# Nine filter taps laid next to each other per position, and GpSimd adding them with a stride of nine words

## The chip, the core and the metric

The kernel runs on one core of a Trainium2 chip. A core has five engines that run their own instruction streams and meet at semaphores: TensorE (PE in the profile, its weight loads PEld), VectorE (DVE), ScalarE (ACT), GpSimd (POOL) and SyncE (SP), which here only starts DMAs. The metric is the device time of one execution in microseconds; lower is better.

## What is computed

The input is 8 images of 64 channels, 256 x 256, in fp32. Layer 0 is a group norm, a gate and an update by 1 x 1 convolutions, and a gated scan along the width and then the height. Layer 1 normalises, takes a 2-D Fourier transform, filters magnitude and phase with weights that it makes from the spectrum itself, transforms back, and ends in a small feed-forward network. The change touches only the filter:

```python
K2 = 9                                    # 3 x 3 taps
fgn_in = concatenate([mag, phase], axis=1)
h = gelu(conv2d(fgn_in, fgn1_w, fgn1_b, 'SAME', groups=C))
filters = conv2d(h, fgn2_w, fgn2_b, 'VALID')      # 2 * C * 9 channels
mag_f, phase_f = split(filters, 2, axis=1)
mag_f = softmax(mag_f.reshape(B, C, K2, Hf, Wf), axis=2)
phase_f = softmax(phase_f.reshape(B, C, K2, Hf, Wf), axis=2)
fm = sum(unfold_k(mag) * mag_f, axis=2)            # nine shifted copies, weighted
fp = sum(unfold_k(phase) * phase_f, axis=2)
fc = complex(fm * cos(fp), fm * sin(fp))
```

So for each position of each of 128 planes (64 magnitudes, 64 phases) there are nine logits, their softmax, and a weighted sum over the 3 x 3 neighbourhood.

## The kernel before

Six stages follow each other: group norm statistics, the gated scan, the forward spectrum, the dynamic filter, the inverse spectrum, the feed-forward network. The change lies in the fourth, `dynamic_filter`.

There the 128 planes of one image are the partitions. A plane is cut into 20 chunks of 1680 positions, so there are 160 chunks in all; a chunk is 10 tiles of 168 positions (`TILE`), so there are 1600 tiles. `T` numbers the tiles, and `t` is 0 or 1, the parity of the tile and the buffer that it uses. The instruction stream of each engine is a loop over three chunks. What each engine does for a tile, in the order of its own stream:

- **TensorE**: L990 (`weigh`) makes the 9 x 168 logits of the next tile, T + 1, in `df_ps_logit` (PSUM, three taps per bank, two buffers). It may start when ScalarE has read the logits of tile T - 1 out of that buffer. L1000 then subtracts the largest logit from all nine of tile T, by a matmul with minus the identity; it waits for `max_done` from VectorE. L981 (`convolve`) does half of a 3 x 3 convolution for a later chunk.
- **ScalarE**: L1037 takes Exp of the 1512 shifted logits and writes them as `df_terms` (two buffers). L1043 copies the rows of the plane around the tile into `df_ps_window`, once VectorE has finished the product of the tile before. On every second tile L1025 copies a result of the convolution. Once in a chunk each, behind an odd tile, come four groups of longer work: Ln and Exp over the sums (L1054, L1057), the Gelu between two table loads (L1031, L1079), Abs and a copy (L1061, L1062), and Sin between two table loads (L1067, L1069).
- **VectorE**: L1146 (`find_max`) finds the largest of the nine logits of tile T + 1 for each position. L1160 multiplies the nine terms of tile T with the nine shifted positions of the window into `df_products` (two buffers, so it waits until GpSimd is done with tile T - 2). L1164 sums the nine terms over the taps. Once in a chunk L1171 clamps the filtered phases.
- **GpSimd**: L1100, L1102, L1104 and L1107 add the nine products: four and four taps, then two and two, one and one, and the ninth tap (672, 336, 168 and 168 sums for each partition). Four times in a chunk one multiplication over 840 positions follows (L1118, L1120, L1124, L1126).

`df_terms` and `df_products` are laid out tap by tap, `[128, 9, 168]`: the nine values of one position lie 168 words apart, the 168 positions of one tap side by side. L1037, L1160, L1100 and L1107 walk along the positions with a step of one word. L1164 walks along the taps with a step of 168 words. The logits in PSUM have taps 168 words apart too, and L1146 reads them with that step.

Of the kernel before, what the change touches and what calls it, by code (L numbers as in the profile page):

```python
# [8 lines left out]
ALU = mybir.AluOpType  # L9
ACT = mybir.ActivationFunctionType  # L10
AX = mybir.AxisListType
# [4 lines left out]
P = 128  # L16
KW = S // 2 + 1
GROUPS = 8
TAPS = 9
# [3 lines left out]
TILE = 168  # L23
# [828 lines left out]
def dynamic_filter(nc, d_mp, n_images, cst, d_f):  # L852
# [3 lines left out]
    T3 = 3 * TILE  # L856
# [4 lines left out]
    with ExitStack() as stack:  # L861
# [6 lines left out]
        terms = [m.sb(f"df_terms{t}", [P, TAPS, TILE]) for t in range(2)]  # L868
        products = [m.sb(f"df_products{t}", [P, TAPS, TILE]) for t in range(2)]
# [28 lines left out]
        logits = lambda t: ps_logit[t][:, :, 0:T3]  # L898
# [27 lines left out]
        with nc.Block() as block:  # L926
# [88 lines left out]
            def _(act):  # L1015
# [17 lines left out]
                def tile_step(n, slot, it, t, steps_left):  # L1033
                    T = tile_of(n, it, t)
                    act.wait_ge(weight_summed, T + 1)
                    act.wait_ge(shifted, T + 1)
                    act.activation(terms[t][:, :, :].rearrange("p (b c) q -> p b (c q)", b=3), logits(t),  # L1037
                                   ACT.Exp).then_inc(exped, 1)

                    act.wait_ge(multiplied, T + 1)  # L1040
                    first = plane[:, slot * WIN + at(it, t):slot * WIN + at(it, t) + TILE]
                    rows = bass.AP(tensor=first.tensor, offset=first.offset, ap=[list(first.ap[0]), [PW, 3], [1, EDGE]])
                    act.activation(ps_window[:, 0:3 * EDGE].rearrange("p (r q) -> p r q", r=3), rows,  # L1043
                                   ACT.Copy).then_inc(windowed, 1)
                    if steps_left >= AHEAD and t:
                        copy_conv(n + (it + AHEAD) // STEPS, (it + AHEAD) % STEPS)
# [42 lines left out]
            def _(pool):  # L1089
# [5 lines left out]
                def tile_step(n, slot, it, t, steps_left):  # L1095
                    T = tile_of(n, it, t)
                    p = products[t]
# [33 lines left out]
            def _(dve):  # L1131
# [12 lines left out]
                def find_max(T, t):  # L1144
                    dve.wait_ge(logit_mm, T + 1)
                    dve.tensor_reduce(largest[t][:, :], logits(t).rearrange("p b (c q) -> p q b c", q=TILE),  # L1146
                                      AX.XY, ALU.max).then_inc(max_done, 1)

                def tile_step(n, slot, it, t, steps_left):
                    T = tile_of(n, it, t)  # L1150
                    if steps_left or not t:
# [3 lines left out]
                                     ap=[list(first.ap[0]), [EDGE, 3], [1, 3], [1, TILE]])  # L1155
# [4 lines left out]
                    dve.tensor_tensor(products[t][:, :, :].rearrange("p (a b) q -> p a b q", a=3),  # L1160
                                      w[:, :, :].rearrange("p (a b) q -> p a b q", a=3), window,
# [3 lines left out]
                                      w[:, :, :].rearrange("p k q -> p q k"), AX.X, ALU.add).then_inc(weight_summed, 1)  # L1165
# [456 lines left out]
```

## Time and profile before

| what | us |
|---|---|
| median of 3 runs | 21555.1 (21553.92 to 21559.85) |
| the profiled execution's own time | 21543.27 |
| its span, first to last instruction | 21541.5 |
| the filter stage in it, first to last L1000 | 10340 |

The page of the profile gives the busy time of each engine, then the span in 40 slices (a digit is the busy share in tenths; PEclk is the clock that TensorE was granted, in tenths of its full speed), then groups of instructions by line. The filter stage takes slices 14 to 32 or so. A timeline lists an engine's instructions in order; where it shows idle time in brackets, the name behind the arrow is what ended it, and "issue" is a wait for nothing that the profile shows. Matmul durations overlap, so the distance from start to start is the safer reading on every engine; on VectorE and GpSimd it is some 0.08 us less than a listed duration, or more by a semaphore wait.

### The profile page before, as it was taken

How to read it: one execution, taken by the hardware profiler on the slowest of the kernel's cores; microseconds unless marked ns; L12 is line 12 of the kernel's file. 1: busy time of each engine (PE TensorE's matmuls, PEld its weight loads, DVE VectorE, ACT ScalarE, POOL GpSimd, SP SyncE). 2: the span in 40 equal slices, each digit the busy share in tenths (PEclk: the TensorE clock that was granted, in tenths of full speed). 3: DMA queues.
4: the chain of work that ended last, by engine and by line, in shares of the span. 5: the costliest groups of instructions: out<-in, count | busy, mean ns of one | idle time of the engine just before them, and what ended most of it. 6: DMA issues, size and time to landing. Idle time of an engine off the chain costs nothing. (4 is left out here: it accounts for less than half of the span.)

```text
span 21541.5 us, 317583 instructions
## 1 busy us (share of the span) xinstructions
PE 17783.7 (83%) x107478; PEld 12894.1 (60%) x107478; DVE 16367.2 (76%) x14109; ACT 11883.1 (55%) x14268; POOL 9600.1 (45%) x8076
## 2 busy tenths in 40 slices
PE   1766666888888788888888888888888889999998
PEld 0333334777777666666666666666666679983333
DVE  7999996444444899999999999999999952224444
ACT  0666665555555555555555555555555532237776
POOL 0444442111111566666666666666666620002222
PEclk9888888999999888998998989998889989999999
DMA  7333333333333111111111111111111135544444
GB/s 265 135 131 130 134 129 106 79 79 79 79 79 77 34 30 31 29 30 30 29 30 31 29 29 31 29 31 30 29 29 32 29 88 150 151 155 185 182 181 171
DMA packets 986304, 1796.33 MB, mean 83 GB/s; under 512 B 47889, under 2 KB 837009, under 8 KB 878674
## 3 DMA queue, kind: packets, MB, share of 16 engines
q1 hardware_dynamic: 528722, 1109.94, 17.0%
q10 hardware_dynamic: 456704, 674.29, 10.5%
q8 instruction: 598, 9.80, 0.2%
q14 instruction: 280, 2.29, 0.0%
HBM read 970.85 MB, written 813.21 MB: 83 GB/s over the span
## 5 line engine op out<-in xcount | busy, mean ns | idle before, releaser
L990 PE MATMUL df_ps_logit<-df_hidden,df_filter_w 65*128 (+1 forms) x28800 | 4845.9, 326 | 931.9 <-ACT df_terms L1037 795.9
L990 PEld LDWEIGHTS df_ps_logit<-df_hidden,df_filter_w 65*128 65x128 f32 x28800 | 4403.9, 200 | 1423.5 <-issue 1419.9
L1164 DVE TENSOR_REDUCE df_sums<-df_terms 128x1512 f32 (+1 forms) x1600 | 4832.4, 3020 | 0.0
L1037 ACT ACTIVATE df_terms<-df_ps_logit 128x1512 f32<-128x1512 f32 x1600 | 2289.3, 1431 | 3970.3 <-PE df_ps_logit L1000 3956.9
L1100 POOL TENSOR_TENSOR df_partial<-df_products 128x672 f32<-128x672 f32 x1600 | 2592.4, 1620 | 2779.2 <-DVE df_products L1160 2779.2
L1160 DVE TENSOR_TENSOR df_products<-df_terms,df_ps_window 128x1512 f32<-128x1512 f32 x1600 | 2754.2, 1721 | 132.0 <-ACT df_ps_window L1043 90.5
L981 PE MATMUL df_ps_conv<-df_plane,df_conv_w 128*64 128x168 f32 x28800 | 2797.4, 346 | 59.9 <-DMA df_plane<-polar_scratch 55.8
L1146 DVE TENSOR_REDUCE df_largest<-df_ps_logit 128x168 bf16<-128x1512 f32 x1600 | 2759.4, 1725 | 72.8 <-PE df_ps_logit L990 67.5
L981 PEld LDWEIGHTS df_ps_conv<-df_plane,df_conv_w 128*64 128x64 f32 x28800 | 2170.1, 155 | 998.2 <-issue 887.3
L806 DVE COPY fs_mirrored<-fs_by_col 128x256 f32<-128x256 f32 x1024 | 719.1, 748 | 2040.7 <-ACT fs_by_col L718 2039.9
L1434 POOL TENSOR_TENSOR ff_x<-ff_y,ff_x 128x512 f32<-128x512 f32 x512 | 645.0, 1270 | 3375.3 <-DMA ff_x<-image_scratch 1840.3
L1000 PE MATMUL df_ps_logit<-df_largest,df_neg_identity 128*128 128x504 bf16 x4800 | 1557.2, 440 | 540.5 <-DVE df_largest L1146 537.8
L692 PE MATMUL fs_ps_spec<-fs_forward,fs_by_col 128*128 128x258 f32 x4096 | 1171.4, 436 | 475.6 <-issue 437.2
L1102 POOL TENSOR_TENSOR df_partial<-df_partial 128x336 f32<-128x336 f32 x1600 | 1439.3, 900 | 125.5
L692 PEld LDWEIGHTS fs_ps_spec<-fs_forward,fs_by_col 128*128 128x128 f32 x4096 | 871.2, 217 | 688.2 <-issue 488.9
L441 POOL TENSOR_TENSOR sc_feed<-sc_keep,sc_across 128x2048 f32<-128x2048 f32 x128 | 584.1, 4563 | 1479.6 <-DVE sc_across L508 1479.6
L786 POOL TENSOR_TENSOR fs_work_a<-fs_work_a,fs_work_b 128x2064 f32<-128x2064 f32 x64 | 290.7, 4542 | 1851.9 <-ACT fs_work_b L734 1851.9
L1107 POOL TENSOR_TENSOR df_sums<-df_partial,df_products 128x168 f32 (+1 forms) x1600 | 950.9, 594 | 301.0 <-POOL df_partial L1104 295.3
L1000 PEld LDWEIGHTS df_ps_logit<-df_largest,df_neg_identity 128*128 128x128 bf16 x4800 | 455.1, 107 | 1021.2 <-DVE df_largest L1146 713.0
L692 PE MATMUL fs_ps_spec<-fs_forward,fs_mirrored 128*128 128x258 f32 x4096 | 1050.0, 402 | 0.0
L447 POOL TENSOR_TENSOR sc_y<-sc_x,sc_down 128x1024 f32<-128x1024 f32 x256 | 725.4, 2855 | 720.2 <-DVE sc_down L518 720.2
L678 PE MATMUL fs_ps_col<-fs_forward,fs_x 128*128 128x258 f32 x4096 | 976.5, 381 | 49.3 <-DMA fs_x<-xn_scratch 49.3
(174 smaller groups left out, 30596.7 us busy)
## 6 DMA issues: line engine op xcount, KB each, us to landing
df_plane<-polar_scratch SPq DMA_DIRECT2D x320, 486.0 KB, 6.1
filtered_scratch<-df_turned SPq DMA_DIRECT2D x320, 420.0 KB, 4.5
st_x<-in_x SPq DMA_DIRECT2D x64, 2048.0 KB, 7.6
sc_x<-in_x SPq DMA_DIRECT2D x128, 1024.0 KB, 4.9
y_scratch<-sc_y ACTq DMA_DIRECT2D x128, 1024.0 KB, 3.9
xn_scratch<-sc_xn ACTq DMA_DIRECT2D x128, 1024.0 KB, 3.9
fs_x<-xn_scratch SPq DMA_DIRECT2D x256, 512.0 KB, 4.6
image_scratch<-is_image ACTq DMA_DIRECT2D x256, 512.0 KB, 3.6
```

The source lines that it names most:

```text
L678: ins = pe.matmul(ps_col[c % 2][:, wt, 0:2 * KW], x_in[c // LOAD][:, t, c % LOAD, wt * P:wt * P + P], forward[:, t, 0, :], start=(t == 0), ...
L692: ins = pe.matmul(ps_spec[c % 2][:, kt, 0:2 * KW], left, forward[:, wt, 0 if ri == 0 else 1 + kt, :], start=(wt == 0 and ri == 0), stop=(w ...
L981: ins = pe.matmul(ps_conv[half * C:half * C + C, 0:TILE], conv_w[:, tap, :], plane[:, window:window + TILE], start=(tap == 0), stop=(tap = ...
L990: ins = pe.matmul(ps_logit[t][:, tap // 3, tap % 3 * TILE:tap % 3 * TILE + TILE], filter_w[:, tap, :], hidden[:, bass.ds(n % 2 * CHUNK + a ...
L1000: ins = pe.matmul(ps_logit[t][:, b, 0:T3], neg_identity[:, :], largest[t][:, :].unsqueeze(1).to_broadcast([P, 3, TILE]), start=False, stop ...
L1037: act.activation(terms[t][:, :, :].rearrange("p (b c) q -> p b (c q)", b=3), logits(t), ACT.Exp).then_inc(exped, 1)
L1100: pool.tensor_tensor(partial[:, :, :], p[:, 0:4, :], p[:, 4:8, :], ALU.add).then_inc(sum_step, 1)
L1102: pool.tensor_tensor(partial[:, 0:2, :], partial[:, 0:2, :], partial[:, 2:4, :], ALU.add).then_inc(sum_step, 1)
L1107: pool.tensor_tensor(sums[:, 1, bass.ds(n % 2 * CHUNK + at(it, t), TILE)], partial[:, 0, :], p[:, 8, :], ALU.add).then_inc(sum_done, 1)
L1146: dve.tensor_reduce(largest[t][:, :], logits(t).rearrange("p b (c q) -> p q b c", q=TILE), AX.XY, ALU.max).then_inc(max_done, 1)
L1160: dve.tensor_tensor(products[t][:, :, :].rearrange("p (a b) q -> p a b q", a=3), w[:, :, :].rearrange("p (a b) q -> p a b q", a=3), window ...
L1164: dve.tensor_reduce(sums[:, 0, bass.ds(n % 2 * CHUNK + at(it, t), TILE)], w[:, :, :].rearrange("p k q -> p q k"), AX.X, ALU.add).then_inc( ...
```

## The change

`df_terms` and `df_products` become `[128, 168, 9]`: the nine taps of a position lie side by side. L1037 still writes `df_terms` from the first word to the last, but now reads PSUM position by position, with a step of 168 words between three taps and of a bank between threes. L1160 writes and reads SBUF from the first word to the last, and reads the window position by position, three adjacent words of each of three rows. L1164 reads `df_terms` from the first word to the last. GpSimd's L1100 reads both of its operands with a step of nine words, L1107 one of its two. No instruction is added, removed or moved: on each of the engines the streams of the two kernels list the same operations in the same order.

```diff
-        terms = [m.sb(f"df_terms{t}", [P, TAPS, TILE]) for t in range(2)]
-        products = [m.sb(f"df_products{t}", [P, TAPS, TILE]) for t in range(2)]
+        terms = [m.sb(f"df_terms{t}", [P, TILE, TAPS]) for t in range(2)]
+        products = [m.sb(f"df_products{t}", [P, TILE, TAPS]) for t in range(2)]
...
-        logits = lambda t: ps_logit[t][:, :, 0:T3]
+        by_position = lambda t: ps_logit[t][:, :, 0:T3].rearrange("p b (c q) -> p q b c", q=TILE)
...
-                    act.activation(terms[t][:, :, :].rearrange("p (b c) q -> p b (c q)", b=3), logits(t),
+                    act.activation(terms[t][:, :, :].rearrange("p q (b c) -> p q b c", b=3), by_position(t),
                                    ACT.Exp).then_inc(exped, 1)
...
-                    p = products[t]
+                    p = products[t][:, :, :].rearrange("p q k -> p k q")
...
-                    dve.tensor_reduce(largest[t][:, :], logits(t).rearrange("p b (c q) -> p q b c", q=TILE),
+                    dve.tensor_reduce(largest[t][:, :], by_position(t),
                                       AX.XY, ALU.max).then_inc(max_done, 1)
...
-                                     ap=[list(first.ap[0]), [EDGE, 3], [1, 3], [1, TILE]])
+                                     ap=[list(first.ap[0]), [1, TILE], [EDGE, 3], [1, 3]])
...
-                    dve.tensor_tensor(products[t][:, :, :].rearrange("p (a b) q -> p a b q", a=3),
-                                      w[:, :, :].rearrange("p (a b) q -> p a b q", a=3), window,
+                    dve.tensor_tensor(products[t][:, :, :].rearrange("p q (a b) -> p q a b", a=3),
+                                      w[:, :, :].rearrange("p q (a b) -> p q a b", a=3), window,
                                       ALU.mult).then_inc(multiplied, 1)
...
                     dve.tensor_reduce(sums[:, 0, bass.ds(n % 2 * CHUNK + at(it, t), TILE)],
-                                      w[:, :, :].rearrange("p k q -> p q k"), AX.X, ALU.add).then_inc(weight_summed, 1)
+                                      w[:, :, :], AX.X, ALU.add).then_inc(weight_summed, 1)
```

## Rows read from the trace of the kernel before

**Rows 1.** The page: busy totals, and the slices of VectorE.

```profile
PE 17783.7 (83%) x107478; PEld 12894.1 (60%) x107478; DVE 16367.2 (76%) x14109; ACT 11883.1 (55%) x14268; POOL 9600.1 (45%) x8076
...
DVE  7999996444444899999999999999999952224444
```

**Rows 2.** The page, part 5: line, engine, tiles, count | busy us, mean ns | idle before.

```profile
L1164 DVE TENSOR_REDUCE df_sums<-df_terms 128x1512 f32 (+1 forms) x1600 | 4832.4, 3020 | 0.0
L1037 ACT ACTIVATE df_terms<-df_ps_logit 128x1512 f32<-128x1512 f32 x1600 | 2289.3, 1431 | 3970.3 <-PE df_ps_logit L1000 3956.9
...
L1160 DVE TENSOR_TENSOR df_products<-df_terms,df_ps_window 128x1512 f32<-128x1512 f32 x1600 | 2754.2, 1721 | 132.0 <-ACT df_ps_window L1043 90.5
...
L1146 DVE TENSOR_REDUCE df_largest<-df_ps_logit 128x168 bf16<-128x1512 f32 x1600 | 2759.4, 1725 | 72.8 <-PE df_ps_logit L990 67.5
```

**Rows 3.** Timeline of VectorE: start us, length us, engine, line, tiles.

```profile
12037.69 1.73 DVE L1146 TENSOR_REDUCE df_largest<-df_ps_logit 128x168 bf16<-128x1512 f32 x1
12039.33 1.73 DVE L1160 TENSOR_TENSOR df_products<-df_terms,df_ps_window 128x1512 f32<-128x1512 f32 x1
12040.97 3.03 DVE L1164 TENSOR_REDUCE df_sums<-df_terms 128x1512 f32 x1
12043.91 1.73 DVE L1146 TENSOR_REDUCE df_largest<-df_ps_logit 128x168 bf16<-128x1512 f32 x1
```

**Rows 4.** Windows: the whole filter stage, and ten tiles in it.

```profile
core 0: us, PE busy (x) PEld busy (x) DVE busy (x) ACT busy (x) POOL busy (x), PEclk, DMA share, GB/s
7110.59:17439.60 10329.01, 8862.14 (x62122) 6956.66 (x62121) 10160.96 (x4950) 6053.41 (x6531) 7052.54 (x7021) 0.90 0.12 29
12030.16:12095.88 65.72, 58.69 (x393) 47.16 (x390) 63.04 (x32) 37.97 (x41) 43.55 (x44) 0.84 0.13 30
```

**Rows 5.** Timeline of TensorE, the rows of L1000 and some of L990.

```profile
12017.66 5.40 PE L990 MATMUL df_ps_logit<-df_hidden,df_filter_w 65*128 x18 [2.76 <-issue]
...
12061.65 0.80 PE L1000 MATMUL df_ps_logit<-df_largest,df_neg_identity 128*128 128x504 bf16 x3
...
12067.39 0.80 PE L1000 MATMUL df_ps_logit<-df_largest,df_neg_identity 128*128 128x504 bf16 x3
...
12072.52 0.80 PE L1000 MATMUL df_ps_logit<-df_largest,df_neg_identity 128*128 128x504 bf16 x3
...
12076.98 3.51 PE L990 MATMUL df_ps_logit<-df_hidden,df_filter_w 65*128 x18 [2.08 <-ACT df_terms L1037]
...
12101.01 0.80 PE L1000 MATMUL df_ps_logit<-df_largest,df_neg_identity 128*128 128x504 bf16 x3
...
12107.05 0.80 PE L1000 MATMUL df_ps_logit<-df_largest,df_neg_identity 128*128 128x504 bf16 x3
...
12109.51 2.83 PE L990 MATMUL df_ps_logit<-df_hidden,df_filter_w 65*128 x18 [0.37 <-ACT df_terms L1037]
12112.18 0.80 PE L1000 MATMUL df_ps_logit<-df_largest,df_neg_identity 128*128 128x504 bf16 x3
...
12119.24 0.80 PE L1000 MATMUL df_ps_logit<-df_largest,df_neg_identity 128*128 128x504 bf16 x3
```

**Rows 6.** Timeline of GpSimd.

```profile
12020.65 1.61 POOL L1100 TENSOR_TENSOR df_partial<-df_products 128x672 f32<-128x672 f32 x1 [0.34 <-DVE df_products L1160]
...
12024.53 1.97 POOL L1126 TENSOR_TENSOR df_turned<-df_turned,df_sums 128x840 f32<-128x840 f32 x1
```

**Rows 7.** The page, part 5: GpSimd elsewhere, contiguous and with a nine-word stride.

```profile
L1434 POOL TENSOR_TENSOR ff_x<-ff_y,ff_x 128x512 f32<-128x512 f32 x512 | 645.0, 1270 | 3375.3 <-DMA ff_x<-image_scratch 1840.3
...
L441 POOL TENSOR_TENSOR sc_feed<-sc_keep,sc_across 128x2048 f32<-128x2048 f32 x128 | 584.1, 4563 | 1479.6 <-DVE sc_across L508 1479.6
...
L447 POOL TENSOR_TENSOR sc_y<-sc_x,sc_down 128x1024 f32<-128x1024 f32 x256 | 725.4, 2855 | 720.2 <-DVE sc_down L518 720.2
```

**Rows 8.** Groups by line, ScalarE in the scan stage.

```profile
L401 ACT ACTIVATE sc_gate<-sc_ps_gate,sc_bias 128x512 f32<-128x512 f32 x512 | 608.4, 1188 | 414.4 <-PE sc_ps_gate L353 406.8
...
L403 ACT ACTIVATE sc_keep<-sc_ps_gate,sc_neg_bias 128x512 f32<-128x512 f32 x512 | 337.3, 659 | 0.0
```

## The prediction

> **What bounds the kernel now.** I first read the page's busy totals and slices: VectorE is at 9 tenths or more through the filter stage, slices 14 to 32 [rows 1]. One row of the windows view gives the stage: 10329.01 us from the L1000 of the first tile to that of the 1598th, so 6.47 us for each of 1597 tiles and **64.7 us a chunk** of ten tiles, with VectorE busy for 10160.96 of it [rows 4]. Then the timeline of VectorE: from start to start L1146 takes 1.64 us, L1160 1.64, L1164 2.94, together 6.22 us a tile [rows 3]. L1164 is the odd one: the three work on 1512 elements each, yet it takes 3020 ns and the others 1725 and 1721 [rows 2]. So VectorE alone asks for 62.2 us a chunk, and about 1.2 for L1171, 63.4 in all.
>
> But a second bound stands right behind it, and the expected gain ends there. TensorE and ScalarE form a loop: L1000 of a tile releases the Exp of L1037 (1431 ns, [rows 2]), whose end releases the logits of L990, behind which the next L1000 stands. Where VectorE is not late, the timeline of TensorE shows 5.13 us from one L1000 to the next (12067.39 to 12072.52, or 12107.05 to 12112.18, where L990 still waited 0.37 us for the Exp) [rows 5]. Four times in a chunk ScalarE has longer work in front of an Exp, and that tile takes longer: 6.04 us with Ln and Exp (12101.01 to 12107.05), 7.06 with Gelu (12112.18 to 12119.24), 5.74 with Abs (12061.65 to 12067.39), and 7.13 with Sin (L1000 at 12072.52, L990 at 12076.98, and the 2.67 us that L990 takes at the full clock until the next L1000, as from 12109.51 less its wait, to 12112.18, [rows 5]). A chunk of this loop is 6 x 5.13 + 6.04 + 7.06 + 5.74 + 7.13 = **56.8 us** at the full clock.
>
> The clock is not always full. The granted clock over the stage is 0.90 [rows 4], its levels being 2.4 and 1.2 GHz, so a fifth of the stage runs at half rate and half of that fifth is lost: 1030 us, 6.5 us a chunk. L990 then takes 5.40 us where it takes 2.83 [rows 5]. A stretch of ten tiles in which TensorE never waited for VectorE took 65.72 us at a clock of 0.84 [rows 4]: 8.9 above the 56.8. The worst place is the top of the loop over three chunks, where L990 idles for 2.76 us on "issue" and then runs at half rate [rows 5].
>
> **Part 1, L1164 with adjacent taps.** The nearest rows are L1146, a reduction of the same size (1725 ns), and L1160, which reads SBUF without a stride (1721) [rows 2]. The reduction should come to 1.64 us from start to start in place of 2.94: 1.30 us less a tile, 13.0 a chunk. From below: the same 2.94, if the stride is not what makes it slow. VectorE would ask for 63.4 - 13.0 = 50.4 us a chunk and be no bound.
>
> **Part 2, L1160 and the window.** It reads and writes the same 1512 elements, the window now in threes out of PSUM. L1146 reads PSUM with 168-word steps and takes 1725 ns against the 1721 of L1160's adjacent reads [rows 2]; so I cost it at nothing. VectorE would have 1.2 us a tile to cover a surplus.
>
> **Part 3, L1037.** It now takes the pattern of L1146 out of PSUM and writes adjacent words as before. VectorE reads that pattern at full rate [rows 2]; no row shows ScalarE reading any stride. I take 0. The other end is the nearest row of ScalarE with a long step, though in its write to SBUF: L401 takes 1188 ns for 512 elements with a nine-word step, L403 659 without [rows 8], so 1.03 ns an element and 1.56 us for 1512. This lies on the loop in full, since L990 already waits for the Exp. The Trainium skill speaks against the change here (PSUM — Partial Sum Buffer, Specifications): PSUM is organised in lines of 8 bytes, and accesses that are not contiguous slow matmuls. For VectorE the trace doesn't agree: L1146 with its 168-word steps loses nothing.
>
> **Part 4, GpSimd.** From the start of L1100 to the start of the multiplication behind L1107 is 3.88 us, and one of those multiplications is 1.97 us, four in a chunk [rows 6]: 38.8 + 7.9 = 46.7 us a chunk. Contiguous additions cost 1270 ns for 512 elements and 4563 for 2048 [rows 7], so 0.17 us and 2.14 ns an element, also with the nine-word step in the write. L447 reads one operand with a nine-word step: 2855 ns for 1024, where 2.36 us would be the contiguous price, so 0.48 ns an element more [rows 7]. L1100 reads both with this step. If each pays 0.48, it gains 0.64 us on 672 elements; L1107, with one such operand, 0.08. That is 4.60 us a tile, 53.9 a chunk. If instead L447's 2.62 ns an element are one fetch for each strided word and half of one for each adjacent word, two strided operands cost 3.49 ns, L1100 2.52 us, and a chunk is 56.5 us. The upper end: the strided operand alone fills the 2.62 ns, two cost 5.24, L1100 is 3.69 us and a chunk 68.2. I take a value between the first two, 55: L447 is the same step on the same engine. With this GpSimd stays just inside the loop of 56.8, and above all inside the loop as it runs with its slow stretches. `df_products` has two buffers, so from the end of a product to the start of the second one after it, 2 x 5.13 - 1.64 = 8.6 us, its 4.7 us of additions may be some 3.9 us late before VectorE waits. The two pairs of multiplications each put it some 2 x (6.6 - 5.1) = 3 us behind. I add 0.1 us a chunk for times when that is not enough.
>
> **The sum.** VectorE 50.4, GpSimd 55, TensorE and ScalarE 56.8 a chunk: the last bounds. To this come the wait at the loop's top (2.76 - 0.37 = 2.4 us in three chunks, 0.8) and the half-rate stretches. The last are bounded by 1.6 us a chunk (only the one behind the loop's top is left, some 4.7 us in three chunks) and by 8.9 - 0.8 = 8.1 (the stretch above is typical). I take 5.3, between the middle of the two, 4.9, and the stage's present 6.5. Together 56.8 + 0.8 + 5.3 + 0.1 = **63.0 us a chunk**, 1.7 below the 64.7 of now, and 160 chunks give 272 us. The other five stages are untouched. From the profiled execution's 21543.3 us that is 21271; the median of the runs stands 12 us higher, so **21283 us**. Thirteen microseconds a chunk are taken from VectorE, and eleven find another bound. With 61 to 65 us a chunk this case reaches from 20960 to 21600.
>
> **Rival 1: the clock holds.** TensorE would idle less for VectorE: its busy share of the stage, 8862 of 10329 us [rows 4], would rise. If that leaves only the half-rate stretch at the loop's top, a chunk is 56.8 + 0.8 + 1.6 = 59.2 us and the kernel takes 21555 - 5.5 x 160 = 20675 us. For it: 12067.39 to 12072.52 and its like show full clock whenever TensorE works on. Against it: the stretch of ten tiles at 0.84 had no wait for VectorE at all, and waits of over 2 us behind Gelu and Sin stay, each followed there by slow matmuls (L990 3.51 us behind a wait of 2.08, [rows 5]).
>
> **Rival 2, slower: the stride on GpSimd.** At L1100's upper end of 3.69 us GpSimd asks for 68.2 us a chunk; it becomes the bound, and L1160 waits for a buffer of `df_products` in nearly every tile. That is 3.5 us x 160 = 560 more, 22115 us. It decides from the point where a GpSimd chunk passes 64.7 us: L1100 at 3.3 us or more. For it: both operands are strided, where L447 had one. Against it: L447's own small surcharge.
>
> **Rival 3, slower: Exp reads PSUM slowly.** At 1.56 us more an Exp the loop's chunk grows by 15.6 to 78.6 us, 13.9 above now, the kernel to 23780 us. A surcharge of 0.17 us an Exp is already enough to cancel the forecast gain, since nothing hides it.
>
> **Rival 4: L1164 does not get shorter**, because what makes it slow is something else than its step. VectorE remains at 63.4, GpSimd stays hidden, and the time is 21555 us.
>
> **Chances.** The forecast case 0.50, of which 0.40 faster by over 0.2%, 0.04 within, 0.06 slower. Rival 1 0.13 (faster). Rival 2 or a milder form of it above 64.7 us a chunk 0.14 (slower). Rival 3 0.12 (slower). Rival 4 0.04 (within 0.2%). The rest, 0.07, I split 0.04 faster, 0.01 within, 0.02 slower. So faster 0.57, same 0.09, slower 0.34; 0.2%, or 43 us, is about what a measurement of this kernel can tell from no change. The range takes in Rival 1 and Rival 2 and leaves out Rival 3 and a part of the rest: 20650 to 22150.
>
> **What would show it.** L1164 at about 1.73 us and VectorE busy for some 80% of the stage, with waits of L1160 for `df_ps_window` or the Exp. L1037 at 1431 ns: if it is longer, Part 3 is wrong. L1100 between 2.26 and 2.52 us: at 3.3 or more, Part 4 is wrong and GpSimd has no idle time before L1100. L990 waiting for L1037 in nearly every tile, 5.13 us between two L1000 as the commonest distance, and L1000 hardly ever waiting for L1146. A granted clock of 0.91 to 0.92 in the stage; above 0.96 it is Rival 1. The forecast is wrong altogether if an instruction whose row I took over, L1160 above all, has a new length.

## The result, and the profile after

| | before | after |
|---|---|---|
| median of the runs | 21557.47 us (4 runs, 21553.92 to 21593.81) | 21195.19 us (4 runs, 21180.86 to 21224.34) |
| the profiled execution, its span | 21543.3, 21541.5 us | 21224.34, 21222.5 us |
| filter stage, 1597 tiles | 10329.01 us, 64.7 us a chunk | 10018.04 us, 62.7 us a chunk |

The changed kernel takes 0.983 of the time before, 95% interval 0.9813 to 0.9847: faster by 362 us. The forecast was 272 us faster. Of the 319 us between the two spans, 311 lie in the filter stage. The other 43 us of the medians' difference are spread of the runs: the profiled execution of after is the slowest of its four, 29 us above their median, and that of before is 14 us below its own.

The page of the kernel after, busy totals and the slices of VectorE and GpSimd, against [rows 1]:

```profile
PE 17653.8 (83%) x107478; PEld 12916.8 (61%) x107478; DVE 14677.6 (69%) x14109; ACT 11888.2 (56%) x14268; POOL 11270.6 (53%) x8076
...
DVE  7999997444444688888888888888888832224444
...
POOL 0444443111111588888888888888888820002222
```

VectorE lost 1690 us of work and GpSimd gained 1671. Both now read 8 tenths all through the stage, where VectorE read 9. The groups by line of the kernel after, against [rows 2] and [rows 6] (line, engine, tiles, count | busy us, mean ns | idle before and what ended most of it):

```profile
L990 PE MATMUL df_ps_logit<-df_hidden,df_filter_w 65*128 (+1 forms) x28800 | 4916.8, 329 | 1184.5 <-ACT df_terms L1037 1055.9
...
L1100 POOL TENSOR_TENSOR df_partial<-df_products 128x672 f32<-128x672 f32 x1600 | 4127.1, 2579 | 802.1 <-DVE df_products L1160 739.3
L1037 ACT ACTIVATE df_terms<-df_ps_logit 128x1512 f32<-128x1512 f32 x1600 | 2290.4, 1431 | 3748.7 <-PE df_ps_logit L1000 3679.2
L1160 DVE TENSOR_TENSOR df_products<-df_terms,df_ps_window 128x1512 f32<-128x1512 f32 x1600 | 2761.1, 1726 | 942.9 <-ACT df_terms L1037 665.2
L1164 DVE TENSOR_REDUCE df_sums<-df_terms 128x1512 f32 (+1 forms) x1600 | 2754.0, 1721 | 273.1 <-POOL df_turned L1126 273.0
L1146 DVE TENSOR_REDUCE df_largest<-df_ps_logit 128x168 bf16<-128x1512 f32 x1600 | 2759.1, 1724 | 253.8 <-PE df_ps_logit L990 248.0
...
L1000 PE MATMUL df_ps_logit<-df_largest,df_neg_identity 128*128 128x504 bf16 x4800 | 1514.0, 430 | 93.6 <-DVE df_largest L1146 92.9
```

The same two lines of TensorE before the change, from the page of the kernel before:

```profile
L990 PE MATMUL df_ps_logit<-df_hidden,df_filter_w 65*128 (+1 forms) x28800 | 4845.9, 326 | 931.9 <-ACT df_terms L1037 795.9
...
L1000 PE MATMUL df_ps_logit<-df_largest,df_neg_identity 128*128 128x504 bf16 x4800 | 1557.2, 440 | 540.5 <-DVE df_largest L1146 537.8
```

L1164 fell from 3020 to 1721 ns. L1160, L1146 and the Exp of L1037 are where they were, within 5 ns. L1100 rose from 1.61 us to 2.58. And on TensorE one wait took another's place: L1000's wait for VectorE's L1146 fell by 447 us, and L990's idle time, most of it for the Exp, rose by 253. The windows view of the whole stage after, from the first tile's L1000 to the 1598th's, against the first of [rows 4]:

```profile
7102.78:17120.82 10018.04, 8745.45 (x62122) 6991.94 (x62121) 8473.85 (x4950) 6053.00 (x6531) 8716.99 (x7020) 0.90 0.13 30
```

TensorE's idle time in the stage is 10018.04 - 8745.45 = 1273 us, where it was 1467: that is 194 of the 311 us, the two changes of its waits. The other 117 are busy time. The granted clock is still 0.90, VectorE is busy for 85% of the stage and GpSimd, which was at 68%, for 87%.

The timeline of TensorE after, the rows of L990 and L1000 (start us, length us, in brackets the idle time before and its releaser), against [rows 5]:

```profile
11254.07 0.80 PE L1000 MATMUL df_ps_logit<-df_largest,df_neg_identity 128*128 128x504 bf16 x3
...
11256.54 2.83 PE L990 MATMUL df_ps_logit<-df_hidden,df_filter_w 65*128 x18 [0.38 <-ACT df_terms L1037]
11259.20 0.80 PE L1000 MATMUL df_ps_logit<-df_largest,df_neg_identity 128*128 128x504 bf16 x3
...
11263.60 3.98 PE L990 MATMUL df_ps_logit<-df_hidden,df_filter_w 65*128 x18 [2.02 <-ACT df_terms L1037]
11267.37 1.47 PE L1000 MATMUL df_ps_logit<-df_largest,df_neg_identity 128*128 128x504 bf16 x3
...
11289.21 2.83 PE L990 MATMUL df_ps_logit<-df_hidden,df_filter_w 65*128 x18 [2.08 <-ACT df_terms L1037]
11291.87 0.80 PE L1000 MATMUL df_ps_logit<-df_largest,df_neg_identity 128*128 128x504 bf16 x3
11296.52 2.83 PE L990 MATMUL df_ps_logit<-df_hidden,df_filter_w 65*128 x18 [2.56 <-issue]
11299.19 1.41 PE L1000 MATMUL df_ps_logit<-df_largest,df_neg_identity 128*128 128x504 bf16 x3
```

From L1000 to L1000 it is 5.13 us where ScalarE has no longer work (11254.07 to 11259.20), as before. Behind Gelu L990 waits 2.02 us and then runs partly at half rate (3.98 us), and L1000 with it (1.47 us, not 0.80). Behind Sin it waited 2.08 us and stayed at the full rate (2.83 us): such a wait is followed by slow matmuls often, not each time. The wait on "issue" at the loop's top is there too, 2.56 us.

### The profile page after: what moved, and what is told of

Read it like the earlier page. It is cut to its first block and busy times, and to the rows that moved or that the text cites. A ratio compares the mean times of both kernels' runs of the same rounds, so it can differ in the third digit from the quotient of the medians.

```text
span 21222.5 us, 317583 instructions
## 1 busy us (share of the span) xinstructions
PE 17653.8 (83%) x107478; PEld 12916.8 (61%) x107478; DVE 14677.6 (69%) x14109; ACT 11888.2 (56%) x14268; POOL 11270.6 (53%) x8076
## 5 line engine op out<-in xcount | busy, mean ns | idle before, releaser
L990 PE MATMUL df_ps_logit<-df_hidden,df_filter_w 65*128 (+1 forms) x28800 | 4916.8, 329 | 1184.5 <-ACT df_terms L1037 1055.9
L990 PEld LDWEIGHTS df_ps_logit<-df_hidden,df_filter_w 65*128 65x128 f32 x28800 | 4465.1, 202 | 1684.5 <-issue 1680.9
L1100 POOL TENSOR_TENSOR df_partial<-df_products 128x672 f32<-128x672 f32 x1600 | 4127.1, 2579 | 802.1 <-DVE df_products L1160 739.3
L1037 ACT ACTIVATE df_terms<-df_ps_logit 128x1512 f32<-128x1512 f32 x1600 | 2290.4, 1431 | 3748.7 <-PE df_ps_logit L1000 3679.2
L1160 DVE TENSOR_TENSOR df_products<-df_terms,df_ps_window 128x1512 f32<-128x1512 f32 x1600 | 2761.1, 1726 | 942.9 <-ACT df_terms L1037 665.2
L1164 DVE TENSOR_REDUCE df_sums<-df_terms 128x1512 f32 (+1 forms) x1600 | 2754.0, 1721 | 273.1 <-POOL df_turned L1126 273.0
L1146 DVE TENSOR_REDUCE df_largest<-df_ps_logit 128x168 bf16<-128x1512 f32 x1600 | 2759.1, 1724 | 253.8 <-PE df_ps_logit L990 248.0
L981 PE MATMUL df_ps_conv<-df_plane,df_conv_w 128*64 128x168 f32 x28800 | 2738.2, 340 | 60.5 <-DMA df_plane<-polar_scratch 56.4
L981 PEld LDWEIGHTS df_ps_conv<-df_plane,df_conv_w 128*64 128x64 f32 x28800 | 2123.7, 152 | 956.3 <-issue 862.0
L1102 POOL TENSOR_TENSOR df_partial<-df_partial 128x336 f32<-128x336 f32 x1600 | 1541.8, 964 | 125.4
L1000 PE MATMUL df_ps_logit<-df_largest,df_neg_identity 128*128 128x504 bf16 x4800 | 1514.0, 430 | 93.6 <-DVE df_largest L1146 92.9
L1107 POOL TENSOR_TENSOR df_sums<-df_partial,df_products 128x168 f32 (+1 forms) x1600 | 999.9, 625 | 301.0 <-POOL df_partial L1104 295.3
L725 ACT ACTIVATE fs_spec<-fs_ps_spec,fs_tiny 128x516 f32<-128x516 f32 x512 | 352.5, 689 | 1113.9 <-PE fs_ps_spec L692 1110.0
```

Source lines behind the costliest of these rows:

```text
L981: ins = pe.matmul(ps_conv[half * C:half * C + C, 0:TILE], conv_w[:, tap, :], plane[:, window:window + TILE], start=(tap == 0), stop=(tap = ...
L990: ins = pe.matmul(ps_logit[t][:, tap // 3, tap % 3 * TILE:tap % 3 * TILE + TILE], filter_w[:, tap, :], hidden[:, bass.ds(n % 2 * CHUNK + a ...
L1000: ins = pe.matmul(ps_logit[t][:, b, 0:T3], neg_identity[:, :], largest[t][:, :].unsqueeze(1).to_broadcast([P, 3, TILE]), start=False, stop ...
L1037: act.activation(terms[t][:, :, :].rearrange("p q (b c) -> p q b c", b=3), by_position(t), ACT.Exp).then_inc(exped, 1)
L1100: pool.tensor_tensor(partial[:, :, :], p[:, 0:4, :], p[:, 4:8, :], ALU.add).then_inc(sum_step, 1)
L1102: pool.tensor_tensor(partial[:, 0:2, :], partial[:, 0:2, :], partial[:, 2:4, :], ALU.add).then_inc(sum_step, 1)
```

## The experiments

The question was where the 13.0 us a chunk went of which only 2.0 arrived, and what of the rest is the loop of TensorE and ScalarE, what is GpSimd, and what the clock. The theory: the loop bounds the kernel after, with GpSimd's stride almost hidden. The rivals: GpSimd is what holds it, or the half-rate stretches are. Each ratio below is against runs of the kernel before on the same chip, whose medians lay at 21537.6 to 21544.98 us, where it was 21557.47 for the kernel after. Two kernels are therefore best compared by these ratios: a distance in us between them is uncertain by some 20 us.

### One layout at a time

The change lays out two tiles anew. First `df_products` alone, `df_terms` being tap after tap as before:

```diff
-        terms = [m.sb(f"df_terms{t}", [P, TILE, TAPS]) for t in range(2)]
+        terms = [m.sb(f"df_terms{t}", [P, TAPS, TILE]) for t in range(2)]
...
-                                     ap=[list(first.ap[0]), [1, TILE], [EDGE, 3], [1, 3]])
+                                     ap=[list(first.ap[0]), [EDGE, 3], [1, 3], [1, TILE]])
...
-                    dve.tensor_tensor(products[t][:, :, :].rearrange("p q (a b) -> p q a b", a=3),
-                                      w[:, :, :].rearrange("p q (a b) -> p q a b", a=3), window,
+                    dve.tensor_tensor(products[t][:, :, :].rearrange("p q (a b) -> p a b q", a=3),
+                                      w[:, :, :].rearrange("p (a b) q -> p a b q", a=3), window,
...
```

> Half of the change: only df_products lie by position, df_terms stay tap by tap, so L1164 keeps its 168-word step; L1160 reads adjacent words and writes with a nine-word step, GpSimd reads with nine. The theory (the gain of the change comes only through L1164's read, 3020 to 1721 ns): VectorE stays at 62 to 64 us a chunk, GpSimd takes about 58, the stage falls back to 64.7 us a chunk or slightly more, 21550 to 21750 us. If a nine-word step in VectorE's write costs as much as the 168-word step in its read did (1.3 us), L1160 takes 3.0 us and the time is near 23600 us. The rival (the layout of the products matters for VectorE or TensorE in another way): a time near that of the changed kernel, 21200 us.

Measured: 23196.56 us, 1.0769 of before (1.0751 to 1.0787): the case in which the step in the write costs VectorE its 1.3 us, though 400 us below the 23600 named for it. Then `df_terms` alone, `df_products` tap after tap as before:

```diff
-        products = [m.sb(f"df_products{t}", [P, TILE, TAPS]) for t in range(2)]
+        products = [m.sb(f"df_products{t}", [P, TAPS, TILE]) for t in range(2)]
...
-                    p = products[t][:, :, :].rearrange("p q k -> p k q")
+                    p = products[t]
...
-                    dve.tensor_tensor(products[t][:, :, :].rearrange("p q (a b) -> p q a b", a=3),
+                    dve.tensor_tensor(products[t][:, :, :].rearrange("p (a b) q -> p q a b", a=3),
```

> The other half: df_terms by position, df_products tap by tap, so GpSimd reads adjacent words (L1100 back to 1620 ns), and L1160 writes with a 168-word step. If that write costs VectorE nothing, VectorE asks for 50 us a chunk, GpSimd for 47, the loop of TensorE and ScalarE stays the bound, and the time is 21050 to 21200 us, at most 150 us below the changed kernel. If the step in the write costs 1.3 us, L1160 takes 3.0 us, VectorE asks for 63.4 us a chunk again and the time is 21500 to 21600 us. The rival, that GpSimd is a bound of the changed kernel, expects 20700 to 21000 us, if the write is free.

Measured: 21419.11 us, 0.9941 (0.9925 to 0.9958), again the case of the costly write, 81 us below its 21500 to 21600. The groups of VectorE with the products alone:

```profile
L1164 DVE TENSOR_REDUCE df_sums<-df_terms 128x1512 f32 (+1 forms) x1600 | 4823.4, 3015 | 0.0
L1160 DVE TENSOR_TENSOR df_products<-df_terms,df_ps_window 128x1512 f32<-128x1512 f32 x1600 | 4639.1, 2899 | 14.3 <-ACT df_terms L1037 6.6
```

And with the terms alone:

```profile
L1160 DVE TENSOR_TENSOR df_products<-df_terms,df_ps_window 128x1512 f32<-128x1512 f32 x1600 | 4829.4, 3018 | 157.3 <-ACT df_ps_window L1043 109.8
...
L1100 POOL TENSOR_TENSOR df_partial<-df_products 128x672 f32<-128x672 f32 x1600 | 2580.3, 1613 | 2669.5 <-DVE df_products L1160 2669.5
...
L1164 DVE TENSOR_REDUCE df_sums<-df_terms 128x1512 f32 (+1 forms) x1600 | 2720.2, 1700 | 4.8
```

VectorE pays 1.17 us for a nine-word step in what it writes and 1.30 for one of 168 words, as much as the 1.30 that the step in its read cost. So each half alone puts the cost of the layout back on VectorE. The two belong together: GpSimd must take the stride so that VectorE has none.

### What GpSimd's stride costs

GpSimd reads adjacent words here (nine wrong products to each sum), nothing else is changed:

```diff
-                    p = products[t][:, :, :].rearrange("p q k -> p k q")
+                    p = products[t][:, :, :].rearrange("p q k -> p (q k)").rearrange("p (k q) -> p k q", k=TAPS)
```

> The changed kernel, but GpSimd adds the products as if they lay tap by tap, with adjacent reads (it adds the wrong nine products of each position; all else is the changed kernel). L1100 falls from 2579 to about 1620 ns and GpSimd from 58 to 47 us a chunk. The theory (TensorE and ScalarE bound the stage, GpSimd's longer reads are hidden): 21100 to 21200 us, 0 to 100 below the changed kernel. The rival (GpSimd at 58 of 62.7 us a chunk stalls VectorE, which waited 268 us for L1126 and 97 us for L1120, and these waits lengthen the chunk): 20800 to 21000 us.

Measured: 21138.18 us, 0.9811 (0.9787 to 0.9835), 57 us below the kernel after; but the intervals of the two ratios overlap, so a difference is not certain, and it is 130 us at most. Windows of its stage, and its lines of TensorE:

```profile
7099.39:17024.20 9924.81, 8681.02 (x62121) 6984.48 (x62120) 8177.11 (x4950) 6041.58 (x6531) 7071.54 (x7021) 0.91 0.13 31
```

```profile
L990 PE MATMUL df_ps_logit<-df_hidden,df_filter_w 65*128 (+1 forms) x28800 | 4941.1, 330 | 1248.7 <-ACT df_terms L1037 1121.3
...
L1000 PE MATMUL df_ps_logit<-df_largest,df_neg_identity 128*128 128x504 bf16 x4800 | 1501.8, 427 | 0.6 <-DVE df_largest L1146 0.6
```

GpSimd's work in the stage falls by 1645 us and the stage by 93. L1000's wait for VectorE goes from 93 us to 0.6, as much as the stage lost (L990's idle time rose by 64 us, and TensorE's busy time fell by 64). 62.1 us a chunk remain with GpSimd nearly at its old load. The rival that GpSimd holds the kernel, with its 20800 to 21000 us, falls.

A kernel in which only one operand of L1100 is strided shows how the stride is priced (`a` is the adjacent view of the run above, so the sums are wrong):

```diff
-                    pool.tensor_tensor(partial[:, :, :], p[:, 0:4, :], p[:, 4:8, :], ALU.add).then_inc(sum_step, 1)
+                    pool.tensor_tensor(partial[:, :, :], p[:, 0:4, :], a[:, 4:8, :], ALU.add).then_inc(sum_step, 1)
```

> One look at the price of GpSimd's step. The changed kernel, but the second operand of L1100 is read in adjacent words (it adds the wrong products), the first still with nine words between them. L1100 took 1620 ns with two adjacent operands and 2579 with two strided ones. If each strided operand has its own surcharge it takes 2.10 us, half way. If a strided word is one fetch and an adjacent word half of one, on top of a loop that costs 2.14 ns an element anyway, as the prediction's middle price had it (2.62 and 3.49 ns an element), it takes 0.17 + 672 x 2.62 ns = 1.93 us, well below half way.

Measured: 21244.28 us, a single run. Its addition (L1101 there), by duration in ns, shortest/median/longest:

```profile
L1101 POOL TENSOR_TENSOR df_partial<-df_products x1600: 1912/1936/1970, 7079.9 to 17160.1; 128x672 f32<-128x672 f32 x178
```

So 1.62 us without a stride, 1.94 with one, 2.58 with two: 0.32 for the first strided operand and 0.64 for the second. The price by fetches expected 1.93 and 2.52 us, the same surcharge twice 2.10 us for one operand: the times fit the first, and the second falls.

### Taking the wait for the Exp off TensorE

If L990's wait for the Exp is what costs, put L1000 of a tile ahead of the logits of the next, so that the subtraction need not stand behind that wait:

```diff
                 def tile_step(n, slot, it, t, steps_left):
-                    if steps_left or not t:
-                        weigh(n + (it * 2 + t + 1) // TILES, (it * 2 + t + 1) % TILES // 2, 1 - t)
                     pe.wait_ge(max_done, tile_of(n, it, t) + 1)
...
                     ins.then_inc(shifted, 1)
+                    if steps_left or not t:
+                        weigh(n + (it * 2 + t + 1) // TILES, (it * 2 + t + 1) % TILES // 2, 1 - t)
```

> The changed kernel with one swap on TensorE: the subtraction of the largest logit (L1000) of tile T is issued in front of the next tile's logits (L990) instead of behind them. L990 of tile T+2 then comes after L1000 of tile T+1, so an Exp has the time of a whole L990 and a convolution to finish, and ScalarE's longer work no longer stands in TensorE's way. The theory (the loop L1000, Exp, L990 with ScalarE's four groups of longer work is what bounds): the waits of L990 for L1037 (1056 us) nearly vanish, a chunk falls to what GpSimd asks for, 58 to 60 us, 20450 to 20800 us, with L1000 now waiting for VectorE's L1146. The rival (TensorE's own work and its half-rate stretches bound): 21100 us or more.

Measured: 22127.42 us, 1.0271 (1.0254 to 1.0288), slower than before. Its groups by line (the subtraction is L998 there):

```profile
L990 PE MATMUL df_ps_logit<-df_hidden,df_filter_w 65*128 (+1 forms) x28800 | 5140.9, 340 | 117.5 <-ACT df_terms L1037 114.2
...
L1164 DVE TENSOR_REDUCE df_sums<-df_terms 128x1512 f32 (+1 forms) x1600 | 2754.4, 1722 | 469.2 <-POOL df_turned L1126 469.2
L998 PE MATMUL df_ps_logit<-df_largest,df_neg_identity 128*128 128x504 bf16 x4800 | 1450.1, 415 | 1786.1 <-DVE df_largest L1146 1656.1
```

L990's wait for the Exp did go, to 114 us, but a longer one replaced it: the logits, the maximum and the subtraction of one tile now follow each other with only the convolution between them on TensorE, so TensorE idles 1656 us for VectorE. The order of the kernel hides the maximum behind the next tile's logits, and that is worth more than the wait. L1164 waited too, for a result of GpSimd (L1126), so I let it wait for the division before that result instead:

```diff
-                    dve.wait_ge(result_done, n)
+                    dve.wait_ge(divided, n)
```

> L1000 issued in front of L990 as in the run before, and L1164 waiting for GpSimd's division of the chunk before the last (divided) in place of its whole result (result_done). That run was slower than both kernels since every delay of VectorE now stands in TensorE's way; its largest single delay was L1164's wait for L1126, 462 us. If that is the cause, 400 to 450 us of its 22127 go: 21650 to 21750 us, still slower than the changed kernel, since L1146 and L1000 stay in a row behind L990. If the order alone is bad (L990, L1146, L1000 in a row at half rate too), it changes by less than 150 us.

Measured: 21924.46 us, 1.0176 (1.0159 to 1.0193), 203 below the run without this line, half of what was expected. L1164's wait is 0.0, but the time partly moved: L998 waits 1826 us for L1146, where it was 1656.

### ScalarE's longer work

Gelu and Sin are replaced by Identity here, without the table loads that were written by hand:

```diff
-                    act.activation(h, h, ACT.Gelu).then_inc(activated, 1)
+                    act.activation(h, h, ACT.Identity).then_inc(activated, 1)
...
-                        act.activation(turned[:, :], turned[:, :], ACT.Sin, bias=quarter[:, 0:1],
+                        act.activation(turned[:, :], turned[:, :], ACT.Identity, bias=quarter[:, 0:1],
...
-                        act.preload_act_table_set("natural_log_exp_and_others")
```

> The changed kernel without Gelu and Sin in the filter: ScalarE computes Identity in their place and loads no tables there, so its two longest groups of extra work shrink by 2.6 us each (the filter's result is another one). The theory (these groups stand in the loop of L1000, Exp and L990 and their waits of 2.1 us set off the half-rate stretches): the tiles of 7.1 us fall to 5.1 to 5.3, the half-rate stretches behind them go, the loop asks for 53 us a chunk, and GpSimd's 58 becomes the bound: 20400 to 20700 us, the granted clock in the stage above 0.95. The rival (TensorE's half-rate stretches have nothing to do with ScalarE's groups): only 2 x 2.0 = 4 us a chunk go at most, 20550 to 20850 us with the clock still near 0.91.

Measured: 21238.6 us, 0.9858 (0.9841 to 0.9874). It missed both numbers, and the timeline of its ScalarE shows why:

```profile
12038.14 1.28 ACT L1054 ACT_TABLE_LOAD   x1
12039.43 1.61 ACT L1054 ACTIVATE df_sums<-df_sums  x1
12041.14 1.28 ACT L1057 ACT_TABLE_LOAD   x1
12042.43 1.60 ACT L1057 ACTIVATE df_sums<-df_sums  x1
12044.06 1.43 ACT L1037 ACTIVATE df_terms<-df_ps_logit 128x1512 f32<-128x1512 f32 x1
```

The hand-written load had brought a table that holds both Ln and Exp. Without it Ln and Exp each load their own, 1.28 us each, in one and the same tile. ScalarE's longer work was not taken away but gathered in fewer tiles. Here the time is held elsewhere: L1000 waits 513 us for VectorE, which waits 497 for GpSimd. The same kernel with the adjacent reads of GpSimd shows that share:

> The kernel without Gelu and Sin, and GpSimd adding with adjacent reads (wrong nine products) as well. The theory: with ScalarE's groups out of the way GpSimd was the next bound, so here, unlike beside the full ScalarE work, the adjacent reads pay: from 58 to 53 or 54 us a chunk, 600 to 700 us less than without Gelu and Sin alone. The rival (GpSimd is never a bound): the same time as without Gelu and Sin alone, within 100 us.

Measured: 20980.79 us, 0.9735 (0.9719 to 0.9752), 258 below the last, and L1000 waits 0.6 us. The 600 to 700 expected were too many; the long tile with the two loads stayed, but how much of the shortfall that is was not measured. Still, the stride that cost 130 us at most in the kernel after costs 258 here, once ScalarE's work lies otherwise: GpSimd is the next bound, close behind.

That gives a better version. L1025 (0.8 us) stands behind the odd tiles, and Ln with Exp, Abs with its copy, and Sin stood behind odd tiles too, so that one Exp had both in front of it. Now they stand behind even ones:

```diff
-                    if tile == 1:
+                    if tile == 2:
...
-                    elif tile == 5:
+                    elif tile == 6:
...
-                    elif tile == 7:
+                    elif tile == 8:
```

> The changed kernel with three of ScalarE's four groups of extra work each one tile later: Ln and Exp behind tile 2, Abs and the copy behind 6, Sin behind 8. Behind an even tile ScalarE has no L1025 (0.8 us), so each group delays the next Exp by some 0.6 us less: 1.6 to 1.9 us a chunk, 250 to 300 us, and with waits of 1.4 us in place of 2.1 behind Sin perhaps fewer half-rate stretches: 20800 to 20950 us. The rival (the loop of TensorE and ScalarE isn't the bound): no change, 21150 to 21250 us.

Measured: **20994.76 us**, 0.9743 (0.9726 to 0.9759), with the same computation: the best version here. It is 200 us below the kernel after, or 190 by the two ratios; 250 to 300 were expected, and the time lies above the 20800 to 20950 named. Its windows row and its timeline of TensorE around Ln and Exp:

```profile
7103.29:16881.72 9778.43, 8848.03 (x62083) 7120.02 (x62080) 8498.19 (x4947) 6074.62 (x6529) 8718.20 (x7020) 0.89 0.13 31
```

```profile
11266.52 0.80 PE L1000 MATMUL df_ps_logit<-df_largest,df_neg_identity 128*128 128x504 bf16 x3
...
11271.66 0.80 PE L1000 MATMUL df_ps_logit<-df_largest,df_neg_identity 128*128 128x504 bf16 x3
11274.19 2.83 PE L990 MATMUL df_ps_logit<-df_hidden,df_filter_w 65*128 x18 [0.43 <-ACT df_terms L1037]
11276.85 0.80 PE L1000 MATMUL df_ps_logit<-df_largest,df_neg_identity 128*128 128x504 bf16 x3
```

The tile with Ln and Exp in front takes 5.19 us (11271.66 to 11276.85), where it took 6.04 in the kernel before. L990's idle time is 934 us instead of 1185, and L1000 waits 2 us for VectorE instead of 93, while TensorE's busy time rose by 103: together the 240 us that the stage lost. The clock did not rise (0.89), which took back a part. This is the plainest sign that the loop of TensorE and ScalarE sets the time: nothing but the order of ScalarE's own work was changed. Some of the gain comes over VectorE, as L1164's wait for L1126 fell from 273 to 159 us too.

With the earlier wait of L1164 in addition (the line shown above):

> ScalarE's three groups behind even tiles (20995 us), and L1164 waiting for the division of the chunk before the last in place of its result, so that it no longer waits for L1126 (157 us, with 90 us more of Exp waiting for L1164). The theory (VectorE is mostly not in TensorE's way): a small gain, 0 to 100 us, 20890 to 20990 us. The rival (GpSimd's lag passed on through L1164 is a bound): 150 us or more.

Measured: 21010.55 us, 0.9755 (0.9738 to 0.9771), the same within the intervals, though L1164 no longer waits at all. The small gain expected (20890 to 20990 us) did not come: the link from GpSimd's result to L1164 costs nothing in this order.

### The clock

Fourteen matmuls whose result nobody reads are put behind the convolution of two steps, so that TensorE has work where it would wait for the Exp after Gelu and Sin:

```diff
+                        if t == 0 and it in (2, 4):
+                            for _ in range(14):
+                                pe.matmul(ps_conv[:, BLK // 2:BLK].rearrange("p (r q) -> p r q", r=2), neg_identity[:, :],
...
```

> The changed kernel with 14 matmuls whose result is never read (minus the identity on itself, 256 columns, some 1.5 us at full rate) on TensorE behind the convolutions of tiles 4 and 8, in front of the L990 that waits 2.1 us for ScalarE's Gelu and Sin groups. The theory that TensorE's half-rate stretches follow from these waits: the granted clock of the stage rises from 0.90 to 0.94 or more and the 2 to 5 us that the slow stretch behind each wait costs are saved in part: 20850 to 21050 us. The rival (the half-rate stretches come anyway, the added matmuls then cost 3 us where they run at half rate): the clock stays near 0.90 and the time is 21200 to 21400 us.

Measured: 21270.67 us, 0.9878 (0.9862 to 0.9895), 75 us above the kernel after and in the range of the rival. Its stage:

```profile
7102.56:17156.16 10053.60, 9046.60 (x66443) 7239.94 (x66440) 8426.63 (x4942) 6032.35 (x6523) 8713.16 (x7012) 0.92 0.13 30
```

L990's idle time fell to 663 us and the clock rose from 0.90 to 0.92, but L1000's wait for VectorE rose from 94 to 350 us. What the clock gave back was lost again to waits and to the added matmuls. With the even tiles and the early wait, and the fourteen matmuls in one of the two places:

> The former with the 14 unread matmuls behind tile 4's convolution alone, where the wait of 2.1 us for the Gelu group is left. If such waits set off the half-rate stretches: 20750 to 20850 us and a higher clock; if not, within 100 us of the former or slower.

Measured: 21153.4 us, 0.9826 (0.981 to 0.9843), 143 us slower than the same kernel without the filling, with 402 us of waits of L1000 for VectorE. So filling TensorE's idle time with unread matmuls was no gain in either kernel.

## Why the prediction was right, and where its sizes were not

- **What bounds the kernel.** VectorE before, the loop of TensorE and ScalarE after: this held. The wait of L1000 for L1146 nearly went, the one of L990 for L1037 grew, and 5.13 us is again the clean distance. That ScalarE's order alone moves the time by some 190 us confirms it.
- **Part 1** held: 1721 ns against the 1.73 us of the forecast. **Part 2** held: L1160 has 1726 ns. **Part 3** held: 1431 ns, so ScalarE reads PSUM with 168-word steps at its full rate, and Rival 3 fell with it. Rival 4 fell with Part 1.
- **Part 4** was too small. L1100 takes 2.58 us, above the 2.52 of the price by fetches and outside the 2.26 to 2.52 that the forecast named as its sign. The choice between additive and fetch-sharing price lay on the wrong side of the middle: the run with one strided operand fits the second. The timeline of GpSimd after gives the chunk:

```profile
11415.40 2.53 POOL L1100 TENSOR_TENSOR df_partial<-df_products 128x672 f32<-128x672 f32 x1 [0.48 <-DVE df_products L1160]
...
11420.30 1.96 POOL L1124 TENSOR_TENSOR df_turned<-df_turned,df_sums 128x840 f32<-128x840 f32 x1
11422.22 2.61 POOL L1100 TENSOR_TENSOR df_partial<-df_products 128x672 f32<-128x672 f32 x1
...
11427.19 1.96 POOL L1126 TENSOR_TENSOR df_turned<-df_turned,df_sums 128x840 f32<-128x840 f32 x1
```

  From L1100 to the multiplication it is 4.90 and 4.97 us, so ten tiles and four multiplications of 1.92 to 1.95 us come to some 57 us a chunk. That is not inside the 56.8 of the clean loop, as the forecast had it with 55, but level with it. It still stays inside the 62.7 that the loop takes with its slow stretches.
- **The slack.** The forecast counted the two buffers of `df_products` and 0.1 us a chunk. It overlooked a tighter link: L1164 waits for GpSimd's result of a chunk. VectorE's timeline of after, and two rows of GpSimd's:

```profile
11429.36 1.73 DVE L1164 TENSOR_REDUCE df_sums<-df_terms 128x1512 f32 x1 [2.42 <-POOL df_turned L1126]
...
11453.27 2.57 POOL L1100 TENSOR_TENSOR df_partial<-df_products 128x672 f32<-128x672 f32 x1
11453.45 3.28 DVE L1171 TENSOR_SCALAR df_turned<-df_sums 64x1680 f32 x1 [1.59 <-POOL df_sums L1120]
11455.92 1.58 POOL L1102 TENSOR_TENSOR df_partial<-df_partial 128x336 f32<-128x336 f32 x1
```

  L1164 waited 273 us in all, where it never waited [rows 2]. L1171 also takes a median of 3.26 us where it took 1.22. In the rows above it starts 0.18 us behind an L1100, and it ends about 0.9 us after that addition has ended: it lasts about as long as the rest of L1100 and its own 1.03 us. The L1102 that starts meanwhile takes 1.58 us in place of 0.90. With GpSimd's adjacent reads L1171 starts where L1100 ends and takes 1.03 us, and there too the L1102 beside it is long (1.69 us in the median). The Trainium skill (SBUF — State Buffer, Who interferes with whom) states that VectorE and GpSimd share a pair of SBUF ports under an exclusive lock; by that rule an operation that needs the pair waits for the other engine, and the trace agrees. Of all this 93 us reached TensorE, 0.6 us a chunk in place of 0.1.
- **The half-rate share.** The forecast took 5.3 us a chunk and a clock of 0.91 to 0.92; it is 0.90. Summed over the stage, L990, L1000 and the convolution L981 are 946 us longer than at their full-rate durations (387, 229 and 330 us), 5.9 us a chunk (970 us before). Yet the chunk is shorter than 56.8 + 0.8 + 0.6 + 5.9 = 64.1, presumably because a part of the slow matmuls fills time in which TensorE would have waited for the Exp; that share was not measured. The forecast's upper bound for this term, 8.9 - 0.8 = 8.1, also took off the wait at the loop's top, which is not in that stretch (12030.16 to 12095.88; the wait ends at 12017.66): it should have stayed 8.9, which moves the middle to 5.3. It is luck that errors of opposite sign left 62.7 against 63.0. **Rival 1** fell; the filled kernels suggest that VectorE and GpSimd would soon have stopped it. **Rival 2** fell at 2.58 us, well short of its 3.3.
- **The sum.** The stage gained 311 us and the medians 362, against 272; 43 of the 362 are the spread of the runs. VectorE's busy share is 85% of the stage, not some 80%.

So the mechanism is shown, by the run that changes only the order of ScalarE's work, and by the swap of waits on TensorE. The terms that were mis-sized are L1100 and with it GpSimd's chunk, the waits that the result link makes, and the half-rate share. The size came out near partly because they offset each other.

L1102 has a mean of 964 ns after and 900 before with nearly the same median (897 and 898): once in a chunk, 159 times in all, it stands beside L1171 as in the rows above and takes 1.57 us in the median. Before, L1171 fell beside an L1107 instead, which then took 1.11 us in place of 0.54.

Three things stay open. What sets off the half-rate stretches is not shown (see the last section). The "issue" wait at the top of the loop was not tried. And whether Gelu and Sin cost anything without table loads in other places was not separated, as the run meant for it brought loads of its own.

## What to carry to other kernels

Before shortening the fullest engine, measure the next loop in the tiles where the fullest engine is not late, from start to start: here 13.0 us a chunk were taken from VectorE and 2.0 arrived. A layout has a price on each engine that touches it, on reads and writes apart; put the stride on the engine with the most room (or on a PSUM read, which was free here), and check the result links of that engine, not only its buffers. When an engine's rare longer work stands in front of a step on the path, move it to a place where no other extra work stands: that was worth some 190 us here, half of the change itself.

## What the runs showed of the hardware

- VectorE, 1512 words of 4 bytes: a read of SBUF with 168-word steps takes 3020 ns, a write with nine-word steps 2899, one with 168-word steps 3018, all adjacent 1721. Reading PSUM with 168-word steps costs it nothing (1725), and ScalarE neither (1431 with or without).
- GpSimd, addition of 672 elements: 1.62, 1.94 and 2.58 us with none, one and both operands at a nine-word step.
- VectorE's clamp of 1680 elements (L1171) and a GpSimd addition did not run beside each other: L1171 took 3.26 us in place of 1.03 when it started just behind an addition of 2.58 us, and the addition that started under it took 0.7 us more, in 159 of 160 chunks.
- In the kernel after L990 waited 1.9 to 2.3 us 328 times; in 72% of these tiles it (over 3.0 us) or the L1000 behind it (over 0.9) ran below the full rate, against 11% of the tiles in which it waited less than 1 us. Before it was 57% of 127, against 22%; with even tiles all of 159, against 8%. So waits and slow matmuls go together, but the waits are not all of it: in the kernel filled in two places no such wait was left, and L990, L1000 and L981 were still 724 us longer than at the full rate, where it was 946 in the kernel after. The granted clock stayed between 0.89 and 0.92 in the stage of the kernels after, with even tiles, with adjacent additions and with filling. I had expected it to rise as TensorE's load did.
- ScalarE loads a table for Ln and another for Exp (1283 ns each) when no load written by hand has brought the one that holds both.
